# Weights of every stage loaded during the normalization ahead of it; the softmax attentions' normalization merged into their pipeline

**Trace summary.** The page is one execution under the profiler, slowest core; times in us unless marked ns, Lnnn a source line. Parts: engine busy times, 40 slices in busy tenths (PEclk is TensorE's granted clock), DMA queues, the critical chain, the costliest instruction groups (busy, mean ns, idle before and its releaser), DMA issues. The chain is left out here.

```text
span 3605.2 us, 47827 instructions
## 1 busy us (share of the span) xinstructions
PE 2787.7 (77%) x15660; PEld 1346.5 (37%) x15660; DVE 2008.1 (56%) x3770; ACT 1731.6 (48%) x3809; POOL 1165.2 (32%) x1144
## 2 busy tenths in 40 slices
PE   6878843568888688867888776649998598986788
PEld 3578811212222344432444433434443122221433
DVE  3663378357772566623566523455555388881576
ACT  5617465315556566642666633312223067776222
POOL 0150333124432788821888611150000433301000
PEclk9988966758888899988999988859999589998899
DMA  1041000032220000000000000000000221210000
GB/s 39 23 83 18 4 0 0 9 80 54 48 37 1 21 2 2 2 7 20 1 2 1 1 7 5 1 28 1 0 0 10 53 55 47 45 20 21 2 0 23
DMA packets 87308, 69.67 MB, mean 19 GB/s; under 512 B 42936, under 2 KB 80592, under 8 KB 86832
## 3 DMA queue, kind: packets, MB, share of 16 engines
q1 hardware_dynamic: 87088, 66.93, 8.7%
HBM read 47.51 MB, written 19.40 MB: 19 GB/s over the span
## 5 line engine op out<-in xcount | busy, mean ns | idle before, releaser
L1326 DVE TENSOR_REDUCE l3a_mx<-l3a_psa 128x1 f32<-128x512 f32 x512 | 320.4, 684 | 105.5 <-PE l3a_psa L1175 101.9
L1265 ACT ACTIVATE l3a_pt<-l3a_pss 128x512 f32<-128x512 f32 x512 | 270.4, 600 | 90.4 <-PE l3a_pss L1185 86.6
L1323 DVE CUSTOM_DVE_ANT_0 l1a_psa<-l1a_psa,l1a_maskw 128x384 f32<-128x384 f32 (+3 forms) x512 | 238.9, 520 | 131.7 <-PE l1a_psa L1175 129.7
L2193 PE MATMUL l1l_psm<-l1l_w,l1l_h 128*128 128x512 f32 x512 | 260.8, 634 | 29.1 <-POOLq L2410 27.0
L1265 ACT ACTIVATE l1a_pt<-l1a_pss 128x256 f32<-128x256 f32 (+3 forms) x512 | 189.8, 447 | 155.9 <-PE l1a_pss L1185 152.7
L2295 ACT ACTIVATE l1l_p<-l1l_pss,l1l_bias,l1l_rn 128x128 f32<-128x128 f32 x512 | 227.8, 454 | 34.5 <-DVE l1l_bias L2364 16.9
L1760 ACT ACTIVATE l2fx_sg<-l2fx_psa 128x512 f32<-128x512 f32 (+1 forms) x136 | 81.2, 597 | 241.5 <-PE l2fx_psa L1705 241.5
L2429 POOL TENSOR_TENSOR l1l_turnable<-l1l_prod 128x256 f32<-128x256 f32 x256 | 180.5, 726 | 31.1 <-issue 30.6
L2417 POOL TENSOR_TENSOR l1l_rn<-l1l_ss,l1l_half 128x16 f32<-128x16 f32 x64 | 187.2, 2926 | 9.7 <-issue 9.1
L2344 DVE TENSOR_REDUCE l1l_ss<-l1l_sq 128x8 f32<-128x512 f32 x128 | 87.5, 686 | 155.5 <-ACT l1l_sq L2278 155.1
L1175 PE MATMUL l3a_psa<-l3a_kst,l3a_qst 48*128 48x512 bf16 x512 | 145.3, 423 | 28.2 <-DMA l3a_kst<-l3a_scratch 21.6
(11 more groups left out here) (527 smaller groups left out, 6341.3 us busy)
## 6 DMA issues: line engine op xcount, KB each, us to landing
l1a_scratch<-l1a_parts SPq DMA_DIRECT2D x8, 768.0 KB, 3.4
l1a_qst<-l1a_scratch SPq DMA_DIRECT2D x96, 64.0 KB
l1a_kst<-l1a_scratch SPq DMA_DIRECT2D x96, 64.0 KB
l3a_scratch<-l3a_parts SPq DMA_DIRECT2D x8, 768.0 KB, 3.3
l3a_qst<-l3a_scratch SPq DMA_DIRECT2D x96, 64.0 KB
l3a_kst<-l3a_scratch SPq DMA_DIRECT2D x96, 64.0 KB
l0t_w<-in_L_attn_toeplitz SPq DMA_DIRECT2D x32, 80.0 KB, 2.1
l_a_scratch<-l0d_tt SPq DMA_DIRECT2D x1, 2048.0 KB, 6.3
```

The source lines that it names most:

```text
L1265: act.activation(pt[:, n % NPT, g, q_from(kt):SEQ], ps_s[:, (n * G + g) % RING, q_from(kt):SEQ], ACT.Exp, scale=SCALE).then_inc(exped, 1)
L1323: dve.tensor_tensor_reduce(ps_a[:, (n * G + g) % RING, 0:wd], ps_a[:, (n * G + g) % RING, 0:wd], maskw[:, SEQ - wd:], 1.0, -3e38, ALU.add, ...
L1326: dve.tensor_reduce(of, ps_a[:, (n * G + g) % RING, 0:wd], AX.X, ALU.max).then_inc(a_taken, 1)
L2193: mm = pe.matmul(ps, h[:, b % 2, first:first + P], w[:, part * INNER:(part + 1) * INNER], start=True, stop=True)
```

**Old kernel.**

| what | value |
|---|---|
| time, median of 3 (lowest, highest) | 3618.4 us (3605.0, 3619.2) |
| time of the profiled execution | 3606.9 us |
| its span | 3605.2 us |
| TensorE busy, granted clock | 2787.7 us, 0.878 |
| VectorE / ScalarE / GpSimd busy | 2008.1 / 1731.6 / 1165.2 us |
| DMA, mean over the span | 19 GB/s |
| input's load, issued 2.9 us, first transpose | 12.8 us |
| first attention: normalization, then fills and loads, first projection | 684.7 to 701.9, 702.5 to 713, 713.6 us |
| fourth block's attention: first centering, first projection | 2770.9, 2800.2 us |
| last stage: first weight issued, TensorE's wait for the last | 3325.1, 17.1 us |

**Computes.**

```python
x = x + _L0_attn_ref(_layernorm(x), ...)   # delta rule in chunks, FIR branches, gated mix
x = x + _L0_ffn_ref(_layernorm(x), ...)    # a product in the frequency domain
x = x + _L1_attn_ref(_layernorm(x), ...)   # causal softmax attention, 16 heads of 8
x = x + _L1_ffn_ref(_layernorm(x), ...)    # 2 x (local attention, 8 heads of 64; GeGLU)
x = x + _L2_attn_ref(_layernorm(x), ...)   # linear attention
x = x + _L2_ffn_ref(_layernorm(x), ...)    # 32 experts, top 4, plus a shared one
x = x + _L3_attn_ref(_layernorm(x), ...)   # softmax attention with rotary positions
x = x + _L3_ffn_ref(_layernorm(x), ...)    # 8 experts, top 2
```

**Modification.**

- `normalize` takes a list of loads, issued by SyncE, and of fills, made by GpSimd; its block ends only when they have landed. Every stage that had a loading block gives its list there, and tiles are allocated ahead of the normalization. The mixing's weights are loaded in the scan ahead of it, those of both layers of the local attention and the GeGLU in one list.
- `attention` calls `normalize` no more: its own steps begin at -25 and do one sequence's centering a step; the projection of a sequence waits for that sequence. The fills move to GpSimd, all but one slot behind the splits of the first sequence. The first sequence's parts are stored and stacked from two queues, q by SyncE, k by ScalarE.
- `load_x` brings the input in eight DMAs, one a sequence.

```diff
 def normalize(...):
+        @block.sync
+        def _(sp):
+            if fills_first:
+                sp.wait_ge(filled, 1)
+            for dst, src in loads[:first_loads]:
+                sp.dma_start(dst, src).then_inc(scale_loaded, 16)
+            for dst, src in loads[first_loads:]:
+                sp.dma_start(dst, src).then_inc(loaded, 16)
+            at_least(sp, loaded, 16 * len(loads[first_loads:]))
...
         @block.gpsimd
         def _(pool):
+            for dst, value in fills:
+                pool.memset(dst, value)
+                pool.drain()
+            pool.sem_inc(filled, 1)
...
 def attention(nc, xT, xnT, c, t, name, wq, wk, wv, wo, causal, rope):
-    normalize(nc, xT, xnT, c, name + "n", EPS)
...
-    FIRST, LAST = -21, UNITS + LEAD + LAG + 5
+    FIRST, LAST = -25, UNITS + LEAD + LAG + 5
+    MEANS, CENTERED, AHEAD = 3, 4, 2
...
+        centers = lambda b: ps_a[:, b % CENTERED, :] if b % CENTERED < RING else ps_o[:]
+        means = lambda b: ps_s[:, b % MEANS, :]
+        norm_step = lambda at: at - FIRST
...
-        with nc.Block() as block:
-            @block.sync
-            def _(sp):
...
-                sp.wait_ge(loaded, 16 * NLOAD)
-            @block.vector
-            def _(dve):
-                dve.memset(v[:], 0.0)
-                dve.drain()
-                for e in range(2):
-                    dve.memset(v[:, :, :, :, e, 2 * e + 1, :], 1.0)
...
-            @block.gpsimd
-            def _(pool):
-                pool.memset(kst[:], 1.0)
-        clear(nc, ph.sems)
...
             def project(s, n):
+                if s == 0 and n == 0:
+                    pe.wait_ge(loaded, 16 * NLOAD)
+                if n == 0:
+                    pe.wait_ge(normed, s + 1)
...
             for at in steps:
+                if norm_step(at) < NSEQ:
+                    center(norm_step(at))
+                if 0 <= norm_step(at) - AHEAD < NSEQ:
+                    mean(norm_step(at) - AHEAD)
...
         def _(act):
+            def stack_first_k():
+                act.wait_ge(parts_ready, 2)
+                act.dma_start(scratch[0][:, PARTS:, :], parts[:, PARTS:, :]).then_inc(k_stored, 16)
+                act.wait_ge(k_stored, 16)
+                act.wait_ge(slot_filled, 1)
+                for m in range(len(QPART)):
+                    for par in range(2):
+                        act.dma_start(kst[64 * par + D * m:64 * par + D * (m + 1), 0, :, :],
+                                      scratch[0, 64 * par:64 * par + 64, PARTS + KPART[m], :].rearrange("(i d) t -> d i t", d=D)).then_inc(stacked[0], 16)
...
             for at in steps:
+                if 0 <= norm_step(at) - AHEAD < NSEQ:
+                    log(norm_step(at) - AHEAD)
+                if norm_step(at) < NSEQ:
+                    square(norm_step(at))
+                if 0 <= norm_step(at) - AHEAD < NSEQ:
+                    root(norm_step(at) - AHEAD)
+                if norm_step(at) == NSEQ + AHEAD:
+                    stack_first_k()
...
         def _(pool):
+            pool.memset(kst[:, 0], 1.0)
+            pool.drain().then_inc(slot_filled, 1)
...
                     if which < 2:
                         split(s, which, n)
-                    else:
+                    if s == 0 and which == 1 and n == 2:
+                        pool.memset(kst[:, 1:], 1.0)
+                        pool.memset(v[:], 0.0)
+                        pool.drain()
+                        for e in range(2):
+                            pool.memset(v[:, :, :, :, e, 2 * e + 1, :], 1.0)
+                        pool.drain().then_inc(all_filled, 1)
+                    if which == 2:
                         split_maxima(s)
...
         def _(sp):
-            stack(0)
+            stack_first_q()
+            sp.wait_ge(all_filled, 1)
             for s in range(NSEQ):
...
 def l1_ffn(nc, xT, xnT, c, t):
-    normalize(nc, xT, xnT, c, "l1fn", EPS)
-    for layer in range(2):
-        local_attention(nc, xnT, c, t, layer)
-        geglu(nc, xnT, c, t, layer)
+        normalize(nc, xT, xnT, c, "l1fn", EPS, loads=loads)
+        for layer in range(2):
+            local_attention(nc, xnT, c, layer, tables, bandF, *weights[layer][0])
+            geglu(nc, xnT, c, layer, *weights[layer][1])
...
 def load_x(nc, xT, c, t):
...
-            sp.dma_start(x[:], t["L0_attn_hidden_states"].rearrange("b (k p) d -> p (b k) d", p=P)).then_inc(loaded, 16)
+            for b in range(NSEQ):
+                sp.dma_start(x[:, b * TPS:(b + 1) * TPS, :], t["L0_attn_hidden_states"][b].rearrange("(k p) d -> p k d", p=P)).then_inc(x_loaded[b], 16)
```

More of the change, by code:

```diff
@@ L61, in cols, with normalize @@
     return x[:, bass.ds(b * SEQ, n * SEQ)]
-def normalize(nc, xT, xnT, c, name, eps, scale=None, shifted=None, again=None):
+def normalize(nc, xT, xnT, c, name, eps, scale=None, shifted=None, again=None, loads=(), fills=(), fills_first=False, first_loads=0):
     CENTERED, MEANS, RING = 5, 3, 4
@@ L210, in l0_attn @@
             beta = ph.sb("beta", [P, NSEQ * L0_N])
-            delta_inputs(nc, xnT, t, q, k, v, att, tt, beta, heads, tri)
-            short, long = ph.sb("short", [P, TOK]), ph.sb("long", [P, TOK])
+            w = short[:, 0:4 * P].rearrange("p (n d) -> p n d", n=4)
+            wt = long[:, 0:12 * P].rearrange("p (n k d) -> p n k d", n=3, k=4)
+            loads = [(w[:, n, :], t[f"L0_attn_{name}"]) for n, name in enumerate(("Wq", "Wk", "Wv", "Wb_wide"))]
+            loads += [(wt, t["L0_attn_taps"].unsqueeze(0).to_broadcast([P, 3, 4, P])), (heads[:], t["heads4"]), (tri[:], t["tri32"])]
+            normalize(nc, xT, xnT, c, "l0an", EPS, loads=loads)
+            delta_inputs(nc, xnT, w, wt, q, k, v, att, tt, beta, heads, tri)
             delta_inverse(nc, tt, t, v, short, long)
             delta_chunks(nc, q, k, v, att, tt, beta, heads, tri)
-            delta_scan(nc, q, k, att, tt, heads)
-            gated_mix(nc, xT, xnT, t, (short, long, k, v), (q, att, tt))
+            mixing = {n: ph.sb(n, [P, P]) for n in ("w1a", "w1b", "Wo")}
+            mixing.update({n: ph.sb(n, [P, 1]) for n in ("b1", "b2p", "temp", "onorm")})
+            mixing["w2p"] = ph.sb("w2p", [P, L0_C])
+            delta_scan(nc, q, k, att, tt, heads, [(x[:], t[f"L0_attn_{n}"]) for n, x in mixing.items()])
+            gated_mix(nc, xT, xnT, mixing, (short, long, k, v), (q, att, tt))
 L0_H, L0_C = 4, 32
@@ L262, in delta_inputs @@
         with nc.Block() as block:
[L263 to L268, removed]
             @block.vector
@@ L646, in _, with delta_scan @@
                     take_k(at - 1)
-def delta_scan(nc, q, o, bs, ms, heads):
+def delta_scan(nc, q, o, bs, ms, heads, loads):
     H, C, N = L0_H, L0_C, L0_N
@@ L664, in delta_scan, with _ @@
         wide = lambda n, b: s[:, n % 2, b:min(b + 4, NSEQ), :].rearrange("p b d -> p (b d)")
+        loaded = ph.sem("loaded")
         ctx.callback(clear, nc, ph.sems)
         block = ctx.enter_context(nc.Block())
+        @block.sync
+        def _(sp):
+            for dst, src in loads:
+                sp.dma_start(dst, src).then_inc(loaded, 16)
+            sp.wait_ge(loaded, 16 * len(loads))
         @block.gpsimd
@@ L705, in _, with gated_mix @@
                 dve.tensor_tensor(at(o, n), at(o, n), of_all(ps_o, n), ALU.add).then_inc(o_taken, 1)
-def gated_mix(nc, xT, xnT, t, branches, spare):
+def gated_mix(nc, xT, xnT, mixing, branches, spare):
     H, C, N = L0_H, L0_C, L0_N
@@ L715, in gated_mix @@
         ph = Phase(nc, ctx, "l0g")
-        w1a, w1b, w2, wo = ph.sb("w1a", [P, P]), ph.sb("w1b", [P, P]), ph.sb("w2", [P, C]), ph.sb("wo", [P, P])
-        b1, b2, temp, onorm, eps = (ph.sb(n, [P, 1]) for n in ("b1", "b2", "temp", "onorm", "eps"))
+        w1a, w1b, w2, wo, b1, b2, temp, onorm = (mixing[n] for n in ("w1a", "w1b", "w2p", "Wo", "b1", "b2p", "temp", "onorm"))
+        eps = ph.sb("eps", [P, 1])
         xc, sq, ab = (x[:, 0:4 * SEQ].rearrange("p (x s) -> p x s", x=4) for x in spare)
@@ L1000, in l0_ffn @@
         gt, ht, m = (ph.sb(n, [P, P]) for n in ("gt", "ht", "m"))
+        normalize(nc, xT, xnT, c, "l0fn", EPS, loads=(
+            (wr[:], t["L0_ffn_w_freq_real"]), (wi[:], t["L0_ffn_w_freq_imag"]), (cs[:], t["dft"][0]), (sn[:], t["dft"][1]), (csd[:], t["dft"][2]),
+            (snd[:], t["dft"][3]), (snn[:], t["dft"][4]), (bias[:], t["L0_ffn_bias"].unsqueeze(1))))
         ps_m = ph.ps("psm", [P, 2, P])
         ps_y = ph.ps("psy", [P, 2, SEQ])
-        loaded, gh_ready, gh_copied, m_ready, m_copied, y_ready, x_done = (
-            ph.sem(n) for n in ("loaded", "gh_ready", "gh_copied", "m_ready", "m_copied", "y_ready", "x_done"))
+        gh_ready, gh_copied, m_ready, m_copied, y_ready, x_done = (
+            ph.sem(n) for n in ("gh_ready", "gh_copied", "m_ready", "m_copied", "y_ready", "x_done"))
         ctx.callback(clear, nc, ph.sems)
         block = ctx.enter_context(nc.Block())
[L1008 to L1013, removed]
         @block.tensor
         def _(pe):
```

(111 more changed lines are left out.)

179 lines of the change are left out of this document (47 added, 132 removed).

**After the run.** Run time went down by 3.7%.

| | before | changed |
|---|---|---|
| time, median (lowest, highest), 4 runs each | 3613.8 us (3605.0, 3619.2) | 3477.1 us (3472.2, 3481.5) |
| ratio, 95% interval | | 0.9626 (0.9608 to 0.9644) |
| time of the profiled execution, span | 3606.9, 3605.2 us | 3479.2, 3477.5 us |
| TensorE busy, granted clock | 2787.7 us, 0.878 | 2786.8 us, 0.887 |

The medians are 136.7 us apart, the two profiled spans 127.7: before's profiled execution lies 6.9 us under its median, the changed one's 2.1 above. Busy time of every engine stayed within 8 us, as the page of the changed kernel shows; what went is idle time.

What follows compares the result with a forecast made beforehand. Stages run behind barriers, so what ends last at a stage's start adds to the total. Loads and input save 60 us, softmax attentions 28 and 32: 120 off 3618, about 3495 us, 8 times in 10 between 3465 and 3530.

Steps and rivals of the forecast that it cites:

- The softmax attentions give 60 us (28 and 32): Starts of the two softmax attentions: merging normalization, loads and projection saves 28 us in the first, 32 in the fourth block's.
- The second queue shortens the stack from 25 us to some 15: First softmax attention's start: storing and stacking took 25 us with DMA engines 0.60 busy; a second queue makes it some 15.
- The first projection: Softmax attention's start: sequence 0's projection waits for only one normalized sequence, 6 us in.
- The other stages give 60: Weight loads put under normalizations at the other stages' starts save 56 us, the input in eight parts 4.
- Routing gives 8: Third block's routing start: loads under the normalization save 8 us; TensorE stood idle 12.9 us ahead of the logits.
- The last stage gives 16: Last stage's start: weight loads moved under its normalization save 16 us.
- The input gives 4: Kernel's beginning: bringing the input in eight parts saves 4 us.
- two GeGLUs give 10: Starts of the two GeGLUs: loads moved under a normalization save 5 us each.
- 3.8 MB outlast their normalization by 3 to 4 us, so the local attention gives nothing: Local attention: two prologues give 2 us each, but 3.8 MB under one normalization may outlast it by 3 to 4: zero.
- The strongest way to be slower, a mean clock of 0.83: TensorE granted 0.83 instead of 0.88 after shorter gaps: up to 168 us more, ending at 3660; slower had chance 0.02.
- The base: Whole kernel: 120 us come off a profiled 3607 and a median of 3618, giving about 3495.

**Why the prediction was right in direction and range, and where its terms missed.**

The prediction said 3495 us, in 3465 to 3530, from 120 us saved. The measured time is 3477.1 us against 3613.8, ratio 0.9626. The main cause is the one it named: stage starts at which all engines waited for a load, a fill or a barrier were moved under a normalization that runs anyway. TensorE's busy time is 2786.8 us where it was 2787.7, so the 136.7 us are idle time. Half of them are the two softmax attentions' starts, the other half those of the other stages.

- *The softmax attentions give 60 us (28 and 32).* Right. From first centering to first row-maximum product the traces have 64.4 and 75.4 us before, 33.7 and 46.1 changed: 60.0 us. With the attention function alone put back as before, the kernel took 3547.1 us, 70 above the changed one. Normalizing all sequences ahead of the first projection cost 9.5 and 7.6 us of that start. Issuing both halves of the first stack from one queue cost 8.6 in the causal attention; in the rotary one the 2.0 measured are not the queue's. What is left in the causal attention is near the 12 us by which the fills and loads block separated normalization and first projection; in the rotary one some 10 us more are left. There q's half is stored 8.1 us before k's splits end, which may be these; no run isolates it, and this start varied by 5 us between traces of the same code.
- *The second queue shortens the stack from 25 us to some 15.* The stack did take less: 24.6 us from the store to the first product before, 18.5 changed for q and 14.9 for k. With both halves on one queue again, the causal attention's first product came 8.6 us later, 20.6 us behind k's store; in the rotary one the second queue's part is not shown. The prediction had the reason as DMA engines only 0.60 busy; the trace shows one store that waited behind other loads. Besides, q's half no longer waits for k's. The first projection came at 8.0 us, not 6, since it stands behind the fifth centering and the third averaging in TensorE's order, and the fifth centering waits for a buffer.
- *The other stages give 60.* The direction was right, the terms summed to 72.9 in the traces. With each list of loads issued behind its normalization again, in a block of its own, the kernel took 3540.9 us, 64 above.
- *Routing gives 8.* This step failed, and it is the largest miss: it gave 15.4. The prediction counted only TensorE's wait for the logits' weights. The block's end was GpSimd's chain, and the change took four load rounds of 3 us out of it. With these rounds alone put back, the stretch from logits to experts went from 56.4 to 64.6 us, near the 64.0 of before. The waits view of before had the line: GpSimd waited 10.1 us for that table in four pieces.
- *The last stage gives 16.* It gave 12.5, and only 10.0 of it where the term had it, between the first centering and the gate's logits. The prediction took TensorE's whole wait of 17.1 us for the loads'; but part of such a wait is the end of one block and the start of the next, and stays: TensorE still idles 6.7 us there in the changed kernel. The other 2.5 us came ahead of the first centering, where TensorE's idle time fell from 4.25 to 1.75 us, by luck as far as the prediction goes. *The input gives 4* was 6.3, *two GeGLUs give 10* was 11.7.
- *3.8 MB outlast their normalization by 3 to 4 us, so the local attention gives nothing.* They moved at 240 GB/s in that window, and the next block began only 1.1 us later than without. VectorE's wait for the loads, 2.4 us, went, and so the first prologue gave 1.4; it gave no more because VectorE's fill of 3.90 us stands there in both kernels. The second prologue gave 2.6 (4.0 in all):

```profile
1127.81 3.90 DVE L2177 MEMSET l1l_kT<- 128x4608 f32 x1 [0.92 <-issue]
```

- *The strongest way to be slower, a mean clock of 0.83*, didn't come: 0.887 after 0.878. The causal attention gave back 3.7 us at a clock of 0.77 for 0.79, but the same code took 403 to 410 us there in three traces, so this isn't shown to be the change's.
- *The base.* The point was 120 off 3618 with 3 runs; the fourth run moved the median before to 3613.8, and the medians are 136.7 apart where the profiled spans are 127.7 apart. That the sum came within 18 us of the time is partly luck: routing gave 7.4 more than its term and the local attention 4.0, the last stage 3.5 less.

The Trainium skill ("Trainium Kernel Development and Optimization", Key Constraints) says that DMAs from several engines run on the same 16 DMA engines, and that issuing from several saves the sequencer's issue time alone. The trace agrees only in part: twelve loads take SyncE 4.1 us to issue, but k's half on its own queue brought the first product 8.6 us forward in the causal attention, for its store no longer stood behind q's loads (4.8 us in place of 8.0). The Trainium skill ("DMA: Bandwidth & Descriptors", Queues, rings and completion order) says that each DMA engine goes round robin between the queues that have work for it, which would do that. No run here shows the arbitration itself, and in the rotary attention of one trace k's store took 8.0 us on its own queue too.

**What to carry to other kernels.**

Add up what stands between the last useful work of one stage and the first of the next: here a load list cost 0.46 to 0.60 us for each DMA, and from the last issue to the next block's first work 2.8 to 8.8 us, and nearly all of it was free under compute that doesn't need it. Of a block that ends in a barrier, look at every engine's last instruction before crediting one wait: the engine with the shorter list may be the one that holds the rest back. A pipeline's first transfer can be cut so that its first half leaves while the second is computed; a store that something waits for is better on a queue without older loads, as the causal attention's 8.6 us show. Before crediting a few microseconds to a change, look at the same stretch in other traces of the same code: these starts alone varied by 2 and 5 us.

**What the runs showed of the hardware.**

TensorE's granted clock stood at 0.50 (1.2 GHz) for the first 58 us and more of both attentions in every kernel, but for one start of the fourteen with 43 us (the causal one with the attention put back), after a start in which TensorE had little or nothing to do for 14 us or longer. In the kernel before it was 1.00 (2.4 GHz) during the normalization ahead of the local attention, with TensorE busy 14.2 of 18 us. Shortening the idle start from 21 us to some 14 didn't avoid it:

```profile
749.00:800.00 51.00, 44.72 (x135) 12.52 (x135) 41.95 (x185) 7.85 (x20) 10.74 (x13) 0.50 0.30 65
```

That is a window of the kernel before, right behind its idle 21 us; the changed kernel's has the same level:

```profile
696.00:747.00 51.00, 44.23 (x135) 12.29 (x135) 41.76 (x185) 7.75 (x19) 14.89 (x18) 0.50 0.42 78
```

Later in the causal attention the level went up and down with no change of work, and the stretch from its first product to its last addition took from 401 to 412 us between the traces. That is why effects of 10 us at the starts had to be read there and not from medians.

In the routing block a GpSimd copy that otherwise takes 0.61 us took 8.82, beside a scan on VectorE. The timeline of before:

```profile
2404.23 9.36 DVE L2071 TENSOR_TENSOR_SCAN l2g_maskT<-l2g_maskT,l2g_zeros 96x4096 f32<-96x4096 f32 x1 [0.19 <-issue]
...
2405.18 8.82 POOL L2003 CAST l2f_xparts<-main_xnT 128x512 bf16<-128x512 f32 x1
```

It started 1 us after the scan and ended 0.4 us after it. The Trainium skill ("SBUF — State Buffer", SBUF: two separate sides) says that a VectorE operation with two SBUF inputs and a GpSimd operation that reads SBUF lock each other out for a whole instruction; the scan has two inputs and the trace agrees, 8.2 us lost on GpSimd.
